# Global attention with trials and scores in 64 by 64 quarters of TensorE, and alternating banks for the early trials

## The edit

`qS` now holds the query of lane 0 in partitions 0 to 63 and that of lane 1 in 64 to 127, so the projection has two matmuls per part and one high and one low copy per group instead of two. `aX`, in a tensor that is free by then, is `aS` with its halves exchanged, filled by two DMAs per image. `input_of` picks the tensor that has the high (part 0) or low (part 1) input in a lane's partitions. Each matmul of a trial or of scores then takes 64 rows and 64 columns of the array: a trial has 4 of them and leaves out the low part of the input, the scores have 16 instead of 8. TensorE's program handles units in twos: trial, scores, scores, trial, small work, values, values, small work. Trials 2 to 9 alternate between banks 4, 5 and 2, 3. VectorE takes the maximum at the start of its step instead of after the small work, and ScalarE copies the shift one step later. Not shown are the new semaphores, and the waits whose counts halve because a group has one piece instead of two.

```diff
@@ -155,7 +155,7 @@
         w1 = sb("w1", [P, 3, NH1, C])
 
         mix = sb("mix", [P, NPAIR, 2, C])
-        wqk = sb("wqk", [P, 2, NH1, 2, C], F16)
+        wqk = sb("wqk", [P, 2, NH1, C], F16)
 
 
         xall = sb("xall", [P, B * NT, C])
...
@@ -193,6 +193,8 @@
 
         qS = sb("qS", [P, 2, 2, B * TOK], F16)
         kS = sb("kS", [P, 2, B * TOK], F16)
+
+        aX = kS[:, 1, :]
         q0S = kS[:, :, :].rearrange("p i (n t) -> p i n t", n=2)
         q0M = [qS[:, :, :, :].rearrange("p a l (n t) -> p (a l) n t", n=2), q0M1]
         weight = sb("weight", [P, 2, QT, 2])
...
@@ -455,8 +459,13 @@
             img, pair, b = g // (NPAIR * NB), g // NB % NPAIR, g % NB
             return img, pair, img * NB + b, slice(g % 4 * BLK, (g % 4 + 1) * BLK)
 
-        PIECES = [(g, lane) for g in range(NG) for lane in range(2)]
         STEPS = range(STEP0, UNITS + 6)
+
+        EARLY = range(2, 10)
+
+        def try_bank(a):
+
+            return 4 if a in EARLY and a % 2 else 2
 
         def score_banks(t):
 
...
@@ -719,31 +728,39 @@
                 pe.matmul(YB[:, 0:NH0 * C + NH0], OT0[:, T % 2, :], pw0[:, :], start=True, stop=True)\
                   .then_inc(c0["y_filled"], 1)
 
-            def project(n, bank):
-
-                g, lane = PIECES[n]
+            def project(g, bank):
+
                 _, pair, blk, _ = group(g)
                 for part in range(2):
-                    for half in range(2):
-                        m = pe.matmul(bank[half * C:(half + 1) * C, :], wqk[:, part, pair * 2 + lane, half, :],
+                    for lane in range(2):
+                        m = pe.matmul(bank[lane * C:(lane + 1) * C, :], wqk[:, part, pair * 2 + lane, :],
                                       aS[:, blk * BLK:(blk + 1) * BLK], start=(part == 0), stop=(part == 1))
                 m.then_inc(piece_filled, 1)
+
+            def input_of(lane, part):
+
+                return (aS, aX)[lane ^ part][C * lane:C * lane + C, :]
 
             def try_scores(a):
 
                 g, u = divmod(a, NT)
                 img, _, _, toks = group(g)
                 qt, half = u // 2, u % 2
-                if a:
-                    pe.wait_ge(c1["tried_max"], a)
+                before = a - 1 if a - 1 in EARLY else a
+                if before:
+                    pe.wait_ge(c1["tried_max"], before)
+                if a == EARLY.start + 1:
+                    pe.wait_ge(c0["lo_drained"], UN0 // 2)
+                    pe.wait_ge(c0["hi_drained"], UN0 // 2)
                 if u == 0:
-                    pe.wait_ge(piece_drained, 2 * (g + 1))
+                    pe.wait_ge(piece_drained, g + 1)
+                    pe.wait_ge(input_turned[img], 32)
                 q0 = toks.start + qt * P
                 k0 = img * TOK + half * BLK
-                for lane in range(2):
-                    for h0 in (0, C):
-                        mm = pe.matmul(PS[h0:h0 + C, 2 + lane, :], qS[:, 0, lane, q0 + h0:q0 + h0 + C],
-                                       aS[:, k0:k0 + BLK], start=True, stop=True)
+                for h0 in (0, C):
+                    for lane in range(2):
+                        mm = pe.matmul(PS[h0:h0 + C, try_bank(a) + lane, :], qS[C * lane:C * lane + C, 0, 0, q0 + h0:q0 + h0 + C],
+                                       input_of(lane, 0)[:, k0:k0 + BLK], start=True, stop=True)
                 mm.then_inc(c1["tried"], 1)
 
             def scores(t):
...
@@ -755,11 +772,12 @@
                 if t >= 2:
                     pe.wait_ge(c1["exped"], t - 1)
                 k0 = img * TOK + kt * P
-                for part in range(2):
-                    for lane in range(2):
-                        for h0 in (0, C):
-                            mm = pe.matmul(PS[h0:h0 + C, score_banks(t) + lane, :], aS[:, k0 + h0:k0 + h0 + C],
-                                           qS[:, part, lane, toks], start=(part == 0), stop=(part == 1))
+                for n, (q_part, k_part) in enumerate(((0, 0), (0, 1), (1, 0), (1, 1))):
+                    for h0 in (0, C):
+                        for lane in range(2):
+                            mm = pe.matmul(PS[h0:h0 + C, score_banks(t) + lane, :],
+                                           input_of(lane, k_part)[:, k0 + h0:k0 + h0 + C],
+                                           qS[C * lane:C * lane + C, q_part, 0, toks], start=(n == 0), stop=(n == 3))
                 mm.then_inc(c1["scored"], 1)
 
             def glob_values(v):
...
@@ -879,28 +897,20 @@
                             side_wait(pe, ("a", 0, 1))
                         else:
                             pe.wait_ge(c0["biased"], UN0)
-                            pe.wait_ge(piece_drained, 2 * x)
-                        for lane in range(2):
-                            project(2 * x + lane, PS[:, (2, 0, 0)[x] + lane, :])
+                        project(x, PS[:, PIECE_BANKS[x], :])
                 if TRY_STEP <= i < TRY_STEP + AHEAD + STEP0:
                     try_scores(i - TRY_STEP)
 
-            for t in STEPS:
+            def beside(t):
+
                 g, phase = divmod(t, NT)
-                if 0 <= t < UNITS:
-                    scores(t)
-                if 0 <= t + AHEAD < UNITS:
-                    try_scores(t + AHEAD)
-                if 0 <= t - LAG_VAL < UNITS:
-                    glob_values(t - LAG_VAL)
                 if 1 <= g <= NG and phase in (Y_PHASE, Y_PHASE + 1):
                     head_outputs(g - 1, phase - Y_PHASE)
-                n = 2 * (g + 3) + phase - PIECE_PHASE
-                if phase in (PIECE_PHASE, PIECE_PHASE + 1) and 6 <= n < 2 * NG:
-                    pe.wait_ge(piece_drained, n)
+                if phase == PIECE_PHASE and 3 <= g + 3 < NG:
+                    pe.wait_ge(piece_drained, g + 3)
                     if g >= 1:
                         pe.wait_ge(c1["y_drained"], 2 * g)
-                    project(n, small_bank(g))
+                    project(g + 3, small_bank(g))
                 if phase == SHIFT_PHASE and 0 <= g + 1 < NG:
                     if g < 0:
                         pe.wait_ge(c0["out_drained"], NTILE)
...
@@ -931,6 +941,26 @@
                 if t == ROW_T:
                     pe.wait_ge(shift_drained, 2 * (ROW_T // NT + 2))
                     show_row(small_bank(ROW_T // NT))
+
+            for t in STEPS:
+                if t % 2:
+                    if t == STEP0:
+                        try_scores(t + AHEAD)
+                        beside(t)
+                    continue
+
+                if 0 <= t + AHEAD < UNITS:
+                    try_scores(t + AHEAD)
+                if 0 <= t < UNITS:
+                    scores(t)
+                    scores(t + 1)
+                if 0 <= t + 1 + AHEAD < UNITS:
+                    try_scores(t + 1 + AHEAD)
+                beside(t)
+                for v in (t - LAG_VAL, t + 1 - LAG_VAL):
+                    if 0 <= v < UNITS:
+                        glob_values(v)
+                beside(t + 1)
 
             pe.wait_ge(normed, 3 * B + 2)
             turn_state(2, LO)
...
@@ -1119,11 +1149,10 @@
                                          scale=scales["kq".index(what)])
                 ins.then_inc(made, 1)
 
-            def high_query(n, bank):
-
-                g, lane = PIECES[n]
-                act.wait_ge(piece_filled, n + 1)
-                act.activation(qS[:, 0, lane, group(g)[3]], bank, ACT.Copy, scale=1.0 / C).then_inc(piece_high, 1)
+            def high_query(g, bank):
+
+                act.wait_ge(piece_filled, g + 1)
+                act.activation(qS[:, 0, 0, group(g)[3]], bank, ACT.Copy, scale=1.0 / C).then_inc(piece_high, 1)
 
             drain_x(0, "x", 0)
             act.wait_ge(bias_masked, 1)
...
@@ -1189,14 +1217,13 @@
                     act.wait_ge(c1["out_summed"], g)
                     act.activation(OT[:, (g - 1) % 2, :], PS[:, 6 + (g - 1) % 2, :], ACT.Copy)\
                        .then_inc(c1["out_drained"], 1)
-                n = 2 * (g + 3) + phase - PIECE_PHASE
-                if phase in (PIECE_PHASE, PIECE_PHASE + 1) and 6 <= n < 2 * NG:
-                    high_query(n, small_bank(g))
-                if phase == SHIFT_PHASE and 0 <= g + 1 < NG:
+                if phase == PIECE_PHASE + 1 and 3 <= g + 3 < NG:
+                    high_query(g + 3, small_bank(g))
+                if phase == SHIFT_PHASE + 1 and 0 <= g + 1 < NG:
                     act.wait_ge(shift_filled, g + 2)
                     for lane in range(2):
-                        act.activation(qS[0:1, 0, lane, group(g + 1)[3]], small_bank(g)[C * lane:C * lane + 1, :],
-                                       ACT.Copy).then_inc(shift_drained, 1)
+                        act.activation(qS[C * lane:C * lane + 1, 0, 0, group(g + 1)[3]],
+                                       small_bank(g)[C * lane:C * lane + 1, :], ACT.Copy).then_inc(shift_drained, 1)
                 if t == TURN_T:
                     drain_x(1, "y", 2)
```

(42 more changed lines are left out.)

## The program it belongs to

```python
def _L1_attn_ref(x, Wq, Wk, Wv, Wu, bu):
    b, t, e = x.shape          # here 2, 1024, 64
    h = HEADS                  # 8
    scale = e ** (-0.25)
    q = (x @ Wq).reshape(b, t, h, e) * scale
    k = (x @ Wk).reshape(b, t, h, e) * scale
    v = (x @ Wv).reshape(b, t, h, e)
    dot = jnp.einsum('bqhe,bkhe->bhqk', q, k)
    att = jax.nn.softmax(dot, axis=-1)
    out = jnp.einsum('bhqk,bkhe->bqhe', att, v).reshape(b, t, h * e)
    return out @ Wu + bu
...
t = t + _L1_attn_ref(_ln_t(t), L1_attn_Wq, L1_attn_Wk, L1_attn_Wv, L1_attn_Wu, L1_attn_bu)
```

## Baseline

| | before |
|---|---|
| median of 3 runs | 598.47 us (598.18 to 599.26) |
| the profiled execution's own time, and its span | 598.55 us, 596.7 us |
| mean granted clock of TensorE | 0.947 |
| TensorE busy | 518.5 us, 87% of the span |
| VectorE busy | 407.5 us, 68% |
| ScalarE busy | 312.2 us, 52% |
| TensorE in 180 to 240, 240 to 300, 300 to 360, 360 to 420 us | 59.93, 60.00, 60.00, 60.00 us busy, clock 1.00 |
| VectorE in the same stretches | 40.45, 47.51, 43.71, 42.71 us busy |
| VectorE's maximum L1554 | 128 times, 156.6 us, 1223 ns each |
| ScalarE's exponential L1187 | 128 times, 131.0 us, 1024 ns each |

### Profiler output for the unedited kernel

The page is one execution under the profiler, slowest core; times in us unless marked ns, Lnnn a source line. Parts: engine busy times, 40 slices in busy tenths (PEclk is TensorE's granted clock), DMA queues, the critical chain, the costliest instruction groups (busy, mean ns, idle before and its releaser), DMA issues.

```text
span 596.7 us, 10777 instructions
## 1 busy us (share of the span) xinstructions
PE 518.5 (87%) x4207; PEld 278.9 (47%) x4208; DVE 407.5 (68%) x740; ACT 312.2 (52%) x456; POOL 57.8 (10%) x108
## 2 busy tenths in 40 slices
PE   6898889875899999999999999999999562799871
PEld 5565666641344454444444444444444220366621
DVE  5785676677766568778966886767662456898662
ACT  2764558550365655565556555565556243565440
POOL 8161244211010000100000010000000100000000
PEclk9999999997799999999999999999999966999975
DMA  5101000000000000000000000000000000000001
GB/s 112 41 2 37 1 2 1 2 2 0 1 1 1 1 1 2 1 2 1 0 1 2 2 0 2 11 0 2 1 1 1 1 3 14 1 1 1 1 0 36
DMA packets 9897, 4.37 MB, mean 7 GB/s; under 512 B 8948, under 2 KB 9207, under 8 KB 9847
## 3 DMA queue, kind: packets, MB, share of 16 engines
q1 hardware_dynamic: 8566, 3.66, 2.7%
q10 hardware_dynamic: 1281, 0.01, 0.1%
HBM read 2.09 MB, written 0.52 MB: 4 GB/s over the span
## 4 chain that ended last, share of the span: by engine, by line
PE 71%; DVE 14%; issue 8%; ACT 3%; POOL 2%; SPq 0%; DMA 0%; POOLq 0%; DVEq 0%; ACTq 0%
PE PS L761 18%; PE PS L784 18%; PE PS L745 10%; PE PS L521 2%; PE PS L800 2%; PE PS L728 2%; PE PS L493 2%; PE PS L988 2%; PE PS L505 2%; DVE most L1554 2%; PE PS L683 2%; DVE sbias L1600 2%; PE PS L696 1%; PE PS L594 1%; PE PS L710 1%
## 5 line engine op out<-in xcount | busy, mean ns | idle before, releaser
L1554 DVE TENSOR_REDUCE most<-PS 128x2 f32<-128x1024 f32 x128 | 156.6, 1223 | 75.5 <-PE PS L745 74.5
L1187 ACT ACTIVATE PT<-PS 128x1024 f32<-128x1024 f32 x128 | 131.0, 1024 | 98.6 <-PE PS L761 98.3
L761 PE MATMUL PS<-qS,aS 128*64 128x512 f16 x1024 | 133.7, 383 | 0.0
L784 PE MATMUL PS<-PT,V 128*64 128x512 f32 x512 | 130.8, 592 | 0.0
L745 PE MATMUL PS<-aS,qS 128*64 128x512 f16 x512 | 80.0, 394 | 10.9 <-DVE most L1554 10.4
L761 PEld LDWEIGHTS PS<-qS,aS 128*64 128x64 f16 x1024 | 56.6, 111 | 63.0 <-issue 28.3
L1143 ACT ACTIVATE prob<-sbias,negm 128x320 f32<-128x320 f32 (+1 forms) x64 | 34.3, 538 | 36.5 <-DVE negm L1600 35.8
L745 PEld LDWEIGHTS PS<-aS,qS 128*64 128x64 f16 x512 | 28.1, 112 | 42.0 <-DVE most L1554 18.4
L1306 POOL TENSOR_TENSOR rstd<-var,minus_half 128x8 f32<-128x8 f32 (+1 forms) x9 | 13.6, 1506 | 351.9 <-DVE var L1418 351.9
L784 PEld LDWEIGHTS PS<-PT,V 128*64 128x64 f32 x512 | 35.9, 137 | 23.6 <-issue 0.9
L1600 DVE CUSTOM_DVE_ANT_0 sbias<-PS,PT 128x320 f32<-128x320 f32 (+1 forms) x64 | 28.5, 458 | 3.1 <-PE PS L683 2.9
(11 more groups left out here) (196 smaller groups left out, 682.2 us busy)
## 6 DMA issues: line engine op xcount, KB each, us to landing
xall<-in_x_dram SPq DMA_DIRECT2D x2, 256.0 KB, 4.4
qS<-kS SPq DMA_DIRECT2D x4, 128.0 KB, 2.9
q0M<-kS SPq DMA_DIRECT2D x4, 128.0 KB, 2.4
out_dram<-x SPq DMA_DIRECT2D x4, 128.0 KB, 2.1
w<-in_L_attn_Wq_dram SPq DMA_DIRECT2D x2, 128.0 KB, 2.6
w<-in_L_attn_Wk_dram SPq DMA_DIRECT2D x2, 128.0 KB, 2.8
w<-in_L_attn_Wv_dram SPq DMA_DIRECT2D x2, 128.0 KB, 2.7
fc<-in_L_conv_fc_w_dram SPq DMA_DIRECT2D x2, 64.0 KB, 2.5
```

The costliest lines, as they stand in the source:

```text
L761: mm = pe.matmul(PS[h0:h0 + C, score_banks(t) + lane, :], aS[:, k0 + h0:k0 + h0 + C], qS[:, part, lane, toks], start=(part == 0), stop=(pa ...
L784: mm = pe.matmul(PS[cols, 6 + g % 2, :], V[:, img * NT + kt, cols], PT[:, g % 2, lane, kt, :], start=(kt == 0), stop=(kt == NT - 1))
L1187: act.activation(PT[:, g % 2, :, phase, :], PS[:, b0:b0 + 2, :], ACT.Exp).then_inc(c1["exped"], 1)
L1554: dve.tensor_reduce(most[:, g % 2, u // 2, u % 2, :], PS[:, 2:4, :], AX.X, ALU.max, negate=True)\
```

## Expected

The prediction took TensorE, never idle between 180 and 460 us, to bound the stretch where the change acts. Its terms, 25 + 7 + 6 - 19 - 4 = 15 us faster, gave 583.5 us, range 564 to 600.

## Measured

The kernel now needs 3.0% less time.

The changed kernel takes 580.42 us, median of 4 runs (579.62 to 582.42), against 598.87 us (598.18 to 599.44) for the kernel before on the same chip: ratio 0.9698, 95% interval 0.9668 to 0.9727, or 18.5 us less. The profiled execution has a span of 579.3 us at a mean granted clock of 0.954.

The account below looks back on a forecast made before the run.

Parts of the forecast that it names:

- the trial leaves out the low part of the input: Trials on TensorE: four quarters take 0.21 instead of 0.43 us; about 115 trials save 25 us.
- row halves overlap: Trial quarters on TensorE: the two row halves were assumed to overlap as column halves do, so a trial takes 0.21 us.
- the feared 26 us of a partial overlap: Score quarters sharing PSUM partitions overlap only in part: 0.2 us more per unit, 26 us, ending at 609 us; slower 0.14.
- Projection: Projection matmuls on TensorE halve: 64 fewer at 0.107 us each, 7 us saved.
- Early trials: Early trials wait 10.4 us for VectorE's maximum; with two bank pairs perhaps 6 us of it go.
- Change of array shape: TensorE changes array shape twice per pair of units: about 0.3 us per detour, 64 pairs, 19 us added.
- Later hand-overs: Doubled units bring later hand-overs, maxima behind maxima and the shift row behind two exponentials: 4 us added.

## Looking back

### Why the prediction was right, and where its steps were off

The forecast was 583.5 us, 15 us faster; it became 580.4 us, 18.5 us faster. TensorE bounds the global attention, as predicted: between the first and the last scores of the kernel before it waited 0.5 us in all.

**Main cause: the trial leaves out the low part of the input.** Predicted: a trial (the product whose greatest values become the shift) falls from 0.43 to 0.21 us, 25 us in all. The trace shows 0.22 us. With the low product put back alone, in quarters and in the same places, the kernel took 603.6 us, 23.1 us more than the change and 0.9% above the kernel before. The quarters by themselves save nothing: two units of scores take 1.73 us as 32 quarters and took as long as 16 halves before. But in a matmul of 128 rows the high and the low part of the input went through together, and only with 64 rows can one of them be left out. The measurement bears out the assumption of the forecast that row halves overlap; the feared 26 us of a partial overlap did not come. The Trainium skill, "TensorEngine Tiling (Array Packing)", section "Key Properties", says that tiles can load and multiply in parallel, and the trace agrees.

**Projection.** Predicted: 64 fewer matmuls, 7 us. They take 0.107 us each in the trace, and 52 of them stood behind the first scores, 5.6 us. No run put them back alone, so this term is worked out and not shown.

**Early trials: the gain came, but hardly as shorter waits.** Predicted: with two bank pairs about 6 of the 10.4 us go that TensorE waits for VectorE's maximum. Without the alternation the kernel took 585.1 us, 4.7 us more, and its first scores started 4.3 us later. Yet the waits ahead of the first scores fell only from 9.9 to 8.6 us; without the alternation they were 11.4 us. What shows the gain is the pace of the maxima, one every 1.4 us instead of every 1.97. The stretch before the first scores shrank by 7.1 us; the other 2.8 us belong to what else changed there, the shorter trials, the halved projection and copies and the order, and were not tried apart.

**Change of array shape.** Predicted: 0.3 us for each detour, that is from matmuls of 128 rows to quarters and back, 19 us for one in each of the 64 pairs of units. Measured: 0.24 to 0.28 us, so 15 to 18 us. The test is the kernel with quarters but the old order on every engine, where TensorE changes shape in each unit and never waits between first and last scores: 592.1 us, 11.7 us more than the change. Between first and last scores it needs 13.3 us more. Add the 4.2 us that the change waits there, take off 1.1 us for the one unit of values and the one trial that the change has outside this stretch, and 64 more detours come to 16.4 us, or 0.26 us each. The price taken from a 64 by 128 detour was thus nearly right for 64 by 64. The same page and section of the Trainium skill says that changing the tiling mode drains TensorE; both ways of the detour in the trace agree, with 0.12 and 0.12 to 0.15 us.

**Later hand-overs: right in size, but not for a reason that the forecast gave.** The forecast took 4 us for doubled units, and no row of the trace stood behind it. Measured between first and last scores are 4.2 us of waits against 0.5 before, 3.7 more. Behind the last scores the change needs 2.0 us more, about 0.9 of it because four units of values instead of three follow them. That the guess came so near is luck, for the cost hangs on the order of the other engines, which the forecast did not price. With VectorE's maximum behind its small work, and TensorE still taking units in twos, the kernel took 598.9 us: the waits for the maximum rose from 2.2 to 18.6 us and the whole gain was gone. With the maximum first but TensorE one unit at a time, it took 643.3 us, since what TensorE needed at once stood behind a maximum on VectorE or one step later on ScalarE. The new order with the old array shapes took 619.8 us, with 17 us of waits between the scores, 13 of them for the second piece of a group's query. For the quarters, units in twos and the maximum first are thus worth something only together: 580.4 us with both, 592.1 us with neither. That they also need the query in one piece is read from the 13 us of waits in the kernel with the old shapes, and was not tried alone.

The sum between first and last scores, by these measurements: 24.8 off for the trials (117 at 0.43 us against 116 at 0.22), 5.6 for 52 projection matmuls, 0.9 for values moved behind the last scores; 15 to 18 on for the shape, 3.7 for waits. That is 10 to 12 us less, against 11.2 measured. The forecast fell 3.5 us short mainly by the shape, priced 1 to 4 us too high, and by the stretch ahead of the first scores, 7.1 us shorter where 6 were forecast.

### What to carry to other kernels

Array quarters did not speed up work that already filled the array in halves; look for what a packing lets you leave out, and charge about a quarter of a microsecond, as here, for each round trip between array shapes. Batch units to halve those trips only together with the order of the engines that hand banks and operands back: what TensorE needs next must not stand behind work whose own input comes late. Which piece that is depends on the batching. With units in twos the maximum had to come first, and with single units the same order of VectorE and ScalarE cost 51 us (643.3 against 592.1). Testing the order with another part of the change undone can mislead: two kernels lost 18 and 63 us against the change by order alone, and a third, with the old shapes, lost 22 us against the kernel before.

### What was not expected of the hardware

Windows of the kernel before (us, then busy us of PE, PEld, DVE, ACT, POOL, granted clock):

```profile
130.00:140.00 10.00, 6.32 (x55) 2.54 (x54) 7.84 (x12) 2.70 (x6) 1.42 (x4) 1.00 0.00 0
142.00:152.00 10.00, 4.72 (x26) 1.31 (x24) 6.02 (x9) 0.00 (x0) 1.42 (x4) 0.50 0.00 0
158.00:168.00 10.00, 9.54 (x74) 4.19 (x74) 8.21 (x12) 5.65 (x6) 1.65 (x1) 1.00 0.00 0
```

While TensorE waited for maxima in the kernel before, its granted clock fell to 0.50, which is 1.2 GHz. It was busy for 6.32 of the 10 us ahead of the fall, at 1.00. From 154 to 158 us it was busy without a break, first at 0.50 and then at 0.54, and from 158 us the clock stood at 1.00, 2.4 GHz, again. In the slow stretch the four matmuls of a trial lasted 1.06 instead of 0.60 us, and the maxima followed one another every 2.4 us. In the change the clock falls too, to 0.50 from 142 us to the first scores, but two maxima run back to back there, so that one trial of two no longer stands between them. What the slow clock alone cost ahead of the scores was not tried apart.
